# Order of three VectorE operations in the attention heads that carry an input tile

### Which function is being tuned?

```
xn = layernorm(x)
q, k = rope(xn @ Wq), rope(xn @ Wk);  v = xn @ Wv
out = softmax(causal(q k^T / 8)) @ v                  # per head
geo = softmax(causal(qp kp^T)) @ v                    # qp, kp: 3 columns of q, k times a direction
s = (out + scale_h * (geo - out)) @ Wo
g = silu(xn @ W^T + a sparse update from the 2 best of 8 experts)
result = x + s * g
```

### Which lines change?

In VectorE's program of a step, `low_x(t)` stands behind `take_values(g - 1)` and `rotate(t)` of the older tile, where it stood ahead of them. The other engines' programs, the buffers and the semaphores stay.

```diff
                 if route_at(g) is not None:
                     take_counts(b)
-                t = tile_at(g, R_XT)
-                if t is not None:
-                    low_x(t)
                 if behind:
                     take_values(g - 1)
                 t = tile_at(g, R_ROPE)
                 if t is not None:
                     rotate(t)
+                t = tile_at(g, R_XT)
+                if t is not None:
+                    low_x(t)
                 t = tile_at(g, R_NORM)
                 if t is not None:
                     normalise(t)
```

### What does the profiler show before the change?

How to read it: one execution, slowest core, us unless ns; L and a number is a source line. 1 busy time by engine, 2 the same in 40 slices (tenths; PEclk the granted TensorE clock), 3 DMA queues, 4 the chain that set the end, 5 groups by cost and what they waited for, 6 DMA issues and landing times.

```text
span 1151.3 us, 19481 instructions
## 1 busy us (share of the span) xinstructions
PE 1023.5 (89%) x6584; PEld 854.7 (74%) x6584; DVE 763.6 (66%) x1689; ACT 606.6 (53%) x1732; POOL 467.0 (41%) x410
## 2 busy tenths in 40 slices
PE   3867989989979988988889889988999999998997
PEld 2756877877867767777777768877788888886886
DVE  3685777776867786787787675767544444444777
ACT  2133887887766657676667767858111211112332
POOL 2052351451563383365465442324222222206664
PEclk9778999999999999999999997978999999998999
DMA  9101231331220121112111100627545445448997
GB/s 257 66 1 56 92 75 74 110 81 68 57 40 20 52 44 21 38 31 47 40 21 48 30 6 14 239 71 253 165 158 162 157 162 159 160 135 291 358 402 280
DMA packets 66462, 130.71 MB, mean 114 GB/s; under 512 B 14175, under 2 KB 23583, under 8 KB 65657
## 3 DMA queue, kind: packets, MB, share of 16 engines
q1 hardware_dynamic: 48608, 93.41, 23.6%
q0 software_dynamic: 17760, 36.07, 11.5%
HBM read 76.40 MB, written 53.04 MB: 112 GB/s over the span
## 4 chain that ended last, share of the span: by engine, by line
PE 49%; DVE 21%; ACT 16%; DMA 6%; issue 5%; another core or an unknown queue 2%; SPq 0%; DVEq 0%; ACTq 0%
PE O L832 6%; PE sg L1017 5%; ACT PT L1106 4%; PE sg L1018 4%; PE sg L1016 4%; PE work L707 4%; PE cb L707 4%; DMA out<-FO 4%; DVE PT L1395 4%; ACT GT L1117 4%; PE work L724 3%; DVE NM L1376 3%; PE work L725 3%; PE work L726 3%; PE sg L793 2%
## 5 line engine op out<-in xcount | busy, mean ns | idle before, releaser
L1106 ACT ACTIVATE PT<-sg,NM 128x512 f32<-128x512 f32 (+3 forms) x256 | 135.4, 539 | 163.9 <-DVE NM L1376 157.2
L832 PE MATMUL O<-V,CTS 128*128 128x64 f32 x1280 | 173.6, 276 | 0.0
L832 PEld LDWEIGHTS O<-V,CTS 128*128 128x128 f32 x1280 | 166.2, 198 | 2.5
L1395 DVE SCALAR_TENSOR_TENSOR PT<-GT,RR,PT 128x512 f32<-128x512 f32 (+3 forms) x256 | 159.3, 643 | 2.3
L618 POOL TENSOR_SCALAR KG<-KRX,onehot 24x512 fp32r<-24x512 f32 x64 | 111.6, 1744 | 110.2 <-PE sg L810 109.6
L688 POOL DMA_INDIRECT XG<-xn_d,TLI x71 | 72.3, 1018 | 172.0 <-PE work L707 82.6
L1117 ACT ACTIVATE GT<-sg,NMG 128x512 f32<-128x512 f32 (+3 forms) x256 | 137.1, 549 | 7.5 <-PE sg L810 4.6
L1376 DVE TENSOR_REDUCE NM<-sg 128x1 f32<-128x512 f32 (+3 forms) x256 | 115.8, 473 | 35.3 <-PE sg L795 29.1
L1125 ACT ACTIVATE CTS<-cb 128x384 f32<-128x384 f32 (+1 forms) x192 | 105.4, 549 | 23.8 <-PE cb L707 16.9
L707 PE MATMUL cb<-ident,PT 128*128 128x128 f32 x640 | 107.9, 285 | 10.4 <-DVE PT L1395 9.9
L601 POOL TENSOR_TENSOR rstd<-veps,mhalf 128x1 f32<-128x1 f32 x32 | 20.1, 629 | 229.0 <-DVE veps L1284 229.0
(11 more groups left out here) (247 smaller groups left out, 2560.2 us busy)
## 6 DMA issues: line engine op xcount, KB each, us to landing
y_d<-YG SPq DMA_DIRECT2D x71, 256.0 KB
xn_d<-XN SPq DMA_DIRECT2D x32, 256.0 KB, 2.0
upd_d<-DP SPq DMA_DIRECT2D x16, 512.0 KB, 2.7
DP<-upd_d SPq DMA_DIRECT2D x4, 2048.0 KB
FX<-in_L_attn_x SPq DMA_DIRECT2D x32, 256.0 KB
out<-FO SPq DMA_DIRECT2D x32, 256.0 KB
X<-in_L_attn_x SPq DMA_DIRECT2D x28, 256.0 KB
ao_d<-DP SPq DMA_DIRECT2D x14, 512.0 KB, 5.3
```

What stands on the lines that cost most here:

```text
L832: last = pe.matmul(O[:, i, :], CTS[:, g % 2, o:o + P], V[:, n % 3, j, h // REP, :], start=j == 0, stop=j == i)
L1106: act.activation(PT[g % 2][:, OFF[i]:OFF[i] + w], SG[bank][:, at_:at_ + w], ACT.Exp, bias=NM[:, g % 2, i:i + 1], accum_out=LS[:, g % 2, 0, ...
L1395: dve.scalar_tensor_tensor(PT[g % 2][:, cols], GT[:, g % 2, cols], RR[:, g % 2, i:i + 1], PT[g % 2][:, cols], ALU.mult, ALU.add).then_inc( ...
```

### How long did it take before?

| | |
|---|---|
| median of 3 runs | 1147.94 us |
| profiled execution, its own time | 1153.12 us |
| its span | 1151.3 us |
| granted TensorE clock, mean | 0.952 of full speed |
| TensorE matmul busy | 1023.5 us (89%) |
| VectorE busy | 763.6 us (66%) |
| ScalarE busy | 606.6 us (53%) |
| GpSimd busy | 467.0 us (41%) |
| chain that ended last | PE 49%, DVE 21%, ACT 16%, DMA 6%, issue 5% |

### Faster or slower?

The edit cost 2.6% of the run time.

The changed kernel takes 1181.21 us (median of 10 runs, 1174.08 to 1186.94), the kernel before 1149.72 us (10 runs, 1144.72 to 1158.29). The ratio is 1.0264, with a 95% interval of 1.0226 to 1.0302: about 31 us slower. An execution that runs over 1.5% longer than the fastest of its kernel counts as slow; the ratios here compare the others alone, so they differ a little from the quotients of the medians, which are over all runs. The profiled executions took 1180.45 and 1153.12 us. Single runs of either kernel spread over some 13 us, so the two traces show what happened in which step, and the medians how much it is worth.

What follows compares the result with a forecast made beforehand. TensorE was taken to set the pace behind the projection in heads with a tile. 1147.9 + 3.4 - 1.5 was put at about 1149.5 us, 8 times in 10 between 1141 and 1156.

Steps and rivals of the forecast that it cites:

- In head 1 XTL starts 0.48 us late, seven times, 3.4 us.: Seven heads 1 with a tile: values and rotation end at 391.22, XTL starts 0.48 us late, TensorE waits, about 3.4 us.
- Where the idle time is longer than that, XTL is made as early as before.: VectorE's waits for XTH: where longer than the 2.79 us of values and rotation, XTL isn't delayed, as in head 3.
- Little of VectorE's lead survives.: VectorE enters the next head about 3 us earlier, but would wait 3 us longer there for TensorE's scores.
- The small gain of 1 to 2 us: Row maxima, the combination ahead of VectorE's wait and ScalarE's exponentials come earlier, saving small waits: 1 to 2 us in all.
- The way to end slower that I named: Rotation delays XTL in heads 3 or runs longer beside GpSimd: half a microsecond in some 14 heads, 1156 us; slower: 0.17.

### Why was the prediction wrong?

The forecast was 1149.5 us, no change, from a loss of 3.4 us and a gain of 1.5 us (1147.9 + 3.4 - 1.5 is 1149.8, which changes nothing). The kernel takes 1181.2 us, 31 us more than before.

The main cause: VectorE makes XTL, the low part of a tile that TensorE projects, later, and TensorE, which runs in order and sets the pace, waits for it. Its waits for XTL grew from 11.4 us to 28.4 us in the traces, 17.0 of the 27.2 us by which the span grew. With TensorE made to wait for XTL only behind eight products that don't need it, the same change of order cost 15.4 us instead of 31, and the waits for XTL fell to 2.6 us. So late XTL is about half of the loss by that measure, the waits and what hangs on them together. The rest goes with more time at the lower clock (worth up to 9 us there) and with ScalarE's late copies in heads 4 (7.3 us in those traces); the cause of both is open.

- **"In head 1 XTL starts 0.48 us late, seven times, 3.4 us."** The place was right, the size was not. It came from one head, which had the longest idle time of the seven, 2.31 us; TensorE was at the lower clock just ahead of that projection and did not wait for XTL at all. In the trace before, the seven were 1.53, 1.53, 1.07, 2.31, 1.88, 1.88 and 1.53 us, against 2.79 us of values and rotation: 1.1 us late on average, 7.8 us in all. With the new order in those seven heads alone, TensorE's intervals there grew by 13.6 us and the kernel became 1.9% slower (1.0 to 2.7%). Of the 13.6 us, 9.8 are longer waits for XTL: beside the 7.8 us, the values and the rotation themselves took 2.4 us longer in the seven heads, as operations of the rotation ran 0.3 to 0.4 us longer beside GpSimd's work. Some 3.7 us more are the clock: in two of the seven, the projection's matmuls started 0.43 us apart instead of 0.23 us.
- **"Where the idle time is longer than that, XTL is made as early as before."** "That" is the 2.79 us of values and rotation. This step failed outright. With the new order, heads 7 make XTL later too. There VectorE had 3.8 to 4.7 us of idle time, but the values have to wait 1.9 us for TensorE's bank O, and with the old order they stood behind XTL, where that wait was hidden. The new order in those heads alone cost 1.1% (0.4 to 1.8%), though its trace shows the longer wait, 1.6 us, in only two of the six. In heads 3 and 5 the step held: TensorE's waits there stayed at 1.35 and 0.16 us.
- **The steps ahead of head 0 were not priced at all.** The prediction put all 11.4 us of TensorE's waits for XTL down to the heads, but 4.2 us of them fell ahead of head 0. There the rotation waits for ScalarE to empty the projection (4.86 us of idle time, all ahead of the rotation), and XTH follows 0.4 us later. TensorE has nothing else to do: its waits grew from 1.41 to 3.35 us and from 0.88 to 4.03 us. The new order there alone cost 7.7 us of TensorE's time in the trace and 1.0% of the kernel (0.3 to 1.8%).
- **Waits were priced at their length only.** TensorE also spent more time at its lower clock, with matmuls of 0.63 us instead of 0.40 us. Over the runs the granted clock averages 0.9465 after (12 runs) and 0.9564 and 0.9541 in two groups of 13 and 21 runs of the kernel before; as 2 x (1 - clock) x span this is 126 us against 100 and 105 us at the lower level. The Trainium skill (TensorE: Matmul & The Clock Gate, Terms) puts the price of time at a lower clock at that time multiplied by what the clock lacks of full speed, a half here: an estimate of 10 to 13 us for the 21 to 26 us. That the matmuls start 0.43 instead of 0.23 us apart agrees with it. Ahead of head 0 the lower clock began behind the waits of 3.35 and 4.03 us. Inside the heads it mostly did not: in five of the seven heads 1 the projection behind a wait of 1.37 to 2.23 us ran at full clock, and with the waits for XTL down to 2.6 us the new order still had 18 us more at the lower level than the old one. So the size of this term is measured, its cause is not.
- **"Little of VectorE's lead survives."** This held. VectorE runs ahead, and then waits 101.1 us for TensorE's scores where it waited 29.1 us. The small gain of 1 to 2 us didn't show; in heads 4 the earlier start even went with later copies of TensorE's transposes by ScalarE, some 5 us in all. Whether it causes them isn't shown.
- **The range.** The way to end slower that I named was XTL late by half a microsecond more in 14 heads, as the rotation delays it in heads 3 or runs longer beside GpSimd's work. Late XTL was the right mechanism, and the longer rotation was there, for eight of 32 tiles; heads 3 were not delayed. It stopped at 1156 us because heads 7, the steps ahead of head 0 and the clock were missing from it.

### What carries over to other kernels?

Idle time ahead of an instruction is room for another one only from the moment the other's inputs are there, and only if it is long enough in every round: look at each round's row, not at the mean or at one of them, and at the warm-up steps of a pipeline by themselves. What the engine that sets the pace waits for should come first on the engine that makes it, ahead of work whose user has slack. Where that can't be had, let the waiting engine begin with the part that needs less: here TensorE multiplying by XTH before it waits for XTL made the kernel before 0.8% faster.

### What did the runs show of the hardware?

- The scatter between runs of the same kernel goes mostly with TensorE's clock: over 13 runs of the kernel before, span and time at the lower level (100 us on average) go together with a correlation of 0.90, and the spans reach from 1138.3 to 1158.3 us. The same work at heads 54 to 63 was granted 0.58 in one trace and 1.00 in another.
- One operation of the rotation on VectorE (128x640) took 1.11 to 1.20 us for eight of 32 tiles and 0.82 or 0.83 us for the rest. All eight ran beside the same operation of GpSimd (L618); six others that ran beside it in part took 0.82 or 0.83 us.
- A wait of TensorE need not lower its clock: 2.23 us in one head 1 left it at full speed. And the clock fell in another head 1 behind a stretch of 4.2 us in which TensorE was busy for 2.92 us.
- With the new order ScalarE's copy of the transposes in heads 4 started 1.6 to 2.4 us after TensorE began them, instead of 0.9 to 1.7 us (six heads each), at full clock and though the trace shows TensorE done after 0.6 us. I had not expected TensorE's signals to come later than its rows. The cause is open.
